# A mixture-of-experts block: second norm, router and dispatch moved into the attention loop, expert regions without a cap

### Which function is being tuned?

```python
x = _ln(hidden_after_attn, ln2_weight, ln2_bias).reshape(-1, H)      # 8192 x 128
probs = jax.nn.softmax(x.astype(jnp.float32) @ router_weight, axis=-1)
top_p, top_i = jax.lax.top_k(probs, TOP_K)                           # 2 of 8 experts
top_p = top_p / jnp.sum(top_p, -1, keepdims=True)
flat_exp = top_i.reshape(-1)
order = jnp.argsort(flat_exp)
...
cap = int(np.ceil(N * TOP_K / N_EXP * CAP_F))                        # 2560
keep = within < cap
slot = jnp.where(keep, sorted_exp * cap + within, N_EXP * cap)
...
act = jax.nn.gelu(jnp.einsum('ech,ehf->ecf', exp_in, moe_w1), approximate=False)
exp_out = jnp.einsum('ecf,efh->ech', act, moe_w2).reshape(N_EXP * cap, H)
weighted = exp_out * padded_probs[:, None].astype(exp_out.dtype)
moe = jnp.zeros((N, H), exp_out.dtype).at[padded_ids].add(weighted)
return hidden_after_attn + moe.reshape(S, B, H)
```

### What does the change do?

The stage `norm_route` is gone. Its work is done inside the attention's loop, on blocks that the loop finished one to five turns before, at the same 512 tokens a turn, with its PSUM in the banks of the scores (`psL`); the loop runs 8 more turns to drain it. Places are worked out for 1024 tokens at a time, and each expert has a region of 8192 rows, so that no row is dropped at the scatter; a table built after the last block lists 71 chunks of 256 rows with their expert, their first row and the token number from which an expert drops rows. The experts follow this table by register loads, each chunk loading its own weights. Outputs are stored, not added, to two halves of `sums`, one for first and one for second choices, and the combine adds the halves on TensorE. The blank rows (now 75,776 rows) are copied from HBM to HBM during the scan, and `sums` is no longer filled.

Constants, blank rows in the scan, and blank rows that the norms no longer write:

```diff
-SLOTS = NE * CAP
+SEAT = 256
+NSEAT = (2 * NT + NE * (SEAT - 1)) // SEAT
+BLANK = 8 * P
+SLOTS = -(-((NE - 1) * NT + NSEAT * SEAT) // BLANK) * BLANK
...
+            rows = t["slots"][0:SLOTS, :].rearrange("(n p r) d -> n p (r d)", p=P, r=8)
+            blank = t["con"][:, CONST_COLS + BLANK_AT:].rearrange("p (k x) -> p k x", k=NBLANK)
+            for k in range(SLOTS // BLANK):
+                sp.dma_start(rows[k], blank[:, k % NBLANK, :]).then_inc(cleared, 16)
             sp.wait_ge(weights_late, 16 * len(later))
+            sp.wait_ge(cleared, 16 * (SLOTS // BLANK))
...
-            sp.wait_ge(blanked, 1)
-            rows = t["slots"][0:SLOTS, :].rearrange("(n p r) d -> n p (r d)", p=P, r=8)
-            n_rows = SLOTS // (P * 8)
-            for k in range(n_rows):
-                sp.dma_start(rows[k], blank[:, k % 5, :, :].rearrange("p r d -> p (r d)")).then_inc(cleared, 16)
-            sums = t["sums"].rearrange("(n p r) d -> n p r d", p=P, r=8)
-            n_sums = (NT + EMPTY) // (P * 8)
-            for k in range(n_sums):
-                sp.dma_start(sums[k], blank[:, 0, :, 0:D]).then_inc(cleared, 16)
-            sp.wait_ge(cleared, 16 * (n_rows + n_sums))
```

The attention's loop (and the end of `norm_route`):

```diff
+                wait(pe, raw_kept, c - 5)
+                wait(pe, back_kept, c - 6)
+                wait(pe, logit_ready, c - 7)
+                wait(pe, ranked, (c - 8) // 2)
                 for r in range(4):
...
+            def turn(c):
+                pe.wait_ge(added, c + 1)
+                wait(pe, turned, min(c + 6, NBLK))
+                wait(pe, raw_kept, c)
+                for j in range(4):
+                    lo = c * BT + j * P
+                    i = nc.tensor.transpose(psT[:, j * P:(j + 1) * P], E.bufA[:, lo:lo + P], E.ident)
+                i.then_inc(raw_made, 1)
...
+            def turn_back(c):
+                pe.wait_ge(normed, c + 1)
...
+                x = rows[c // 2 % RING]
+                for j in range(4):
+                    i = nc.tensor.transpose(psB[:, j * P:(j + 1) * P], x[:, 4 * (c % 2) + j, 0:D], E.ident)
+                i.then_inc(back_made, 1)
...
+            def count(q):
+                pe.wait_ge(picked, q + 1)
...
+                o = psN[:, 0:NE * PER]
+                nc.tensor.matmul(o, E.const("before"), both[:].rearrange("p e t -> p (e t)"), start=True, stop=False)
+                nc.tensor.matmul(o, E.ones, past[:].rearrange("p e t -> p (e t)"), start=False, stop=True).then_inc(counted, 1)
...
-            for n in range(NBLK + 4):
+            for n in range(NBLK + 8):
                 if n < NBLK:
                     score(n)
                 if n + 1 < NBLK:
                     project_in(n + 1)
+                if 0 <= (c := n - 7) < NBLK:
+                    logits(c)
+                if 0 <= (c := n - 5) < NBLK:
+                    turn(c)
+                if 0 <= (c := n - 6) < NBLK:
+                    turn_back(c)
+                if n >= 9 and n % 2 == 1:
+                    count((n - 9) // 2)
                 if 0 <= (c := n - 2) < NBLK:
                     average(c)
                 if 0 <= (c := n - 3) < NBLK:
                     project_out(c)
+            pe.wait_ge(rank_made, 1)
+            pe.wait_ge(late_in, 16)
+            pe.wait_ge(ranked, NBATCH)
+            nc.tensor.matmul(psT, late_col("same"), fin["excl"], start=True, stop=False)
+            nc.tensor.matmul(psT, late_col("beside"), oh[:].rearrange("p e j -> p (e j)"), start=False, stop=False)
+            nc.tensor.matmul(psT.rearrange("p (e j) -> p e j", e=NE), late_col("sooner"),
+                             fin["tot"].unsqueeze(2).to_broadcast([P, NE, TILES]), start=False, stop=True)
+            nc.tensor.matmul(psB[:, 0:NE], E.ones, fin["tot"], start=True, stop=True).then_inc(count_made, 1)
+            pe.wait_ge(limit_made, 1)
+            nc.tensor.matmul(psG[:, 0:NE], E.ones, fin["under"], start=True, stop=True).then_inc(count_made, 1)
...
+            def scatter(n):
+                if not 0 <= n - 9 < 2 * NBATCH:
+                    return
+                q, k = divmod(n - 9, 2)
+                pool.wait_ge(routed, 2 * q + k + 1)
+                for j in range(PER):
+                    pool.indirect_dma_start(t["slots"], bass.IndirectOffsetOnAxis(ap=idx[q % 2][:, k, j:j + 1], axis=0),
+                                            rows[q % RING][:, j, :], None).then_inc(scattered[q % RING], 16)
...
+                    x = by_row(sc[c % 3])[:, at, :]
                     nc.gpsimd.tensor_tensor(x, x, mx[c % 2][:, at].unsqueeze(2).to_broadcast([P, HALF, S]),
                                             ALU.subtract).then_inc(shifted[h], 1)
+                scatter(c)
+            for n in range(NBLK, NBLK + 9):
+                scatter(n)
+            for k in range(RING):
...
+            def keep_raw(c):
+                q = c // 2
+                act.wait_ge(raw_made, c + 1)
+                wait(act, scattered[q % RING], 16 * 2 * PER * (q // RING))
+                nc.scalar.activation(rows[q % RING][:, 4 * (c % 2):4 * (c % 2) + 4, 0:D],
+                                     psT.rearrange("p (j d) -> p j d", j=4), ACT.Identity).then_inc(raw_kept, 1)
...
+                if 0 <= (c := n - 5) < NBLK:
+                    keep_raw(c)
+                if 0 <= (c := n - 6) < NBLK:
+                    keep_back(c)
+                if 0 <= (c := n - 5) < NBLK:
+                    root(c)
+                if n >= 8 and n % 2 == 0:
+                    act.wait_ge(delta_made, (n - 8) // 2 + 1)
+                    nc.scalar.activation(ew[:], ew[:], ACT.Exp).then_inc(ew_ready, 1)
...
+            def measure(c):
+                dve.wait_ge(raw_kept, c + 1)
+                x = rows[c // 2 % RING]
+                for j in range(4):
+                    i = nc.vector.bn_stats(stats[:, j, :], x[:, 4 * (c % 2) + j, 0:D])
+                i.then_inc(stats_made, 1)
...
+                    i = nc.vector.bn_aggr(mv[:, j, :], stats[:, j, :])
...
+            def keep_logits(c):
+                dve.wait_ge(logit_made, c + 1)
+                nc.vector.tensor_tensor(logit[:, 4 * (c % 2):4 * (c % 2) + 4, :],
...
+            def pick(src, best, out):
+                link(nc.vector.tensor_reduce(best[:], src[:], AX_X, ALU.max))
+                tt(key[:], src[:], wide(best), ALU.is_equal)
+                tt(key[:], key[:], row("rev"), ALU.mult)
+                link(nc.vector.tensor_reduce(km[:], key[:], AX_X, ALU.max))
+                tt(out[:], key[:], wide(km), ALU.is_equal)
+            def choose(q):
+                dve.wait_ge(logit_ready, 2 * q + 2)
+                x = rows[q % RING]
+                pick(logit, m1, pick1)
+                nc.vector.tensor_scalar(x[:, :, D + 3], km[:], -1.0, float(NE), ALU.mult, ALU.add)
+                nc.vector.tensor_copy(x[:, :, D], E.const("token")[:, q * PER:(q + 1) * PER])
+                link(nc.vector.scalar_tensor_tensor(rest[:], pick1[:], -BIG, logit[:], ALU.mult, ALU.add))
+                pick(rest, m2, pick2)
+                nc.vector.tensor_tensor(ew[:], m2[:], m1[:], ALU.subtract).then_inc(delta_made, 1)
+                tt(by_tile(both[:]), pick1[:], pick2[:], ALU.add)
+                nc.vector.tensor_copy(oh[:, :, q * PER:(q + 1) * PER], both[:])
+                link(nc.vector.tensor_tensor_scan(upto8[:].rearrange("p e t -> p (e t)"), E.const("next8"),
+                                                  both[:].rearrange("p e t -> p (e t)"), 0.0, ALU.mult, ALU.add))
+                tt(upto8[:], upto8[:], carried[:].unsqueeze(2).to_broadcast([P, NE, PER]), ALU.add)
+                tt(past[:], upto8[:], both[:], ALU.subtract)
+                nc.vector.tensor_copy(carried[:], upto8[:, :, PER - 1]).then_inc(picked, 1)
...
+            def place(q):
+                x = rows[q % RING]
+                dve.wait_ge(counted, q + 1)
...
+                nc.vector.tensor_tensor(rank[:], by_tile(psN[:, 0:NE * PER].rearrange("p (e t) -> p e t", e=NE)), row("region"),
+                                        ALU.add).then_inc(ranked, 1)
+                dve.wait_ge(ranked, q + 1)
+                dve.wait_ge(ew_ready, q + 1)
+                link(nc.vector.tensor_scalar(wsum[:], ew[:], 1.0, None, ALU.add))
+                link(nc.vector.reciprocal(wsum[:], wsum[:]))
+                nc.vector.tensor_copy(x[:, :, D + 1], wsum[:])
+                nc.vector.tensor_tensor(x[:, :, D + 2], ew[:], wsum[:], ALU.mult)
+                for k, pick_k in enumerate((pick1, pick2)):
+                    tt(sel[:], pick_k[:], rank[:], ALU.mult)
+                    link(nc.vector.tensor_reduce(at[:], sel[:], AX_X, ALU.add))
+                    nc.vector.tensor_copy(idx[q % 2][:, k, :], at[:]).then_inc(routed, 1)
+                    dve.wait_ge(routed, 2 * q + k + 1)
...
+            def tabulate():
+                flat = oh[:].rearrange("p e j -> p (e j)")
...
+                        at_h = slice(h * HALF, (h + 1) * HALF)
```

(207 more changed lines are left out.)

491 lines of the change are left out of this document (155 added, 336 removed).

### Where does the old version spend its time?

The page is one execution under the profiler, slowest core; times in us unless marked ns, Lnnn a source line. Parts: engine busy times, 40 slices in busy tenths (PEclk is TensorE's granted clock), DMA queues, the critical chain, the costliest instruction groups (busy, mean ns, idle before and its releaser), DMA issues. The chain is left out here.

```text
span 1559.3 us, 22341 instructions
## 1 busy us (share of the span) xinstructions
PE 1216.0 (78%) x8384; PEld 697.4 (45%) x8384; DVE 1062.5 (68%) x1757; ACT 846.3 (54%) x1146; POOL 777.1 (50%) x670
## 2 busy tenths in 40 slices
PE   5599999999999998866588887555105999999943
PEld 2243434343434333335455555544103777777632
DVE  5599999999999999969466676676301334343413
ACT  3788888888888876529755564433102333323310
POOL 6464646464645150222233232077772888887880
PEclk8799999999999999978679999555556999999985
DMA  6000000000000000029000000011113555555437
GB/s 251 0 1 0 1 0 1 1 0 0 0 0 1 0 0 0 0 109 335 12 3 3 3 4 2 1 49 54 53 54 98 81 83 83 80 81 75 52 33 221
DMA packets 80462, 71.23 MB, mean 46 GB/s; under 512 B 7760, under 2 KB 70640, under 8 KB 79984
## 3 DMA queue, kind: packets, MB, share of 16 engines
q1 hardware_dynamic: 50928, 46.62, 9.7%
q0 software_dynamic: 27136, 19.15, 8.8%
q10 hardware_dynamic: 2304, 4.20, 0.7%
HBM read 28.99 MB, written 40.96 MB: 45 GB/s over the span
## 5 line engine op out<-in xcount | busy, mean ns | idle before, releaser
L743 DVE TENSOR_TENSOR_SCAN g<-a,w 128x1024 f32<-128x1024 f32 x256 | 560.7, 2263 | 13.6 <-ACT a L476 13.0
L347 PE MATMUL yp<-g,diag_cb 128*128 128x512 f32 x1024 | 479.4, 606 | 41.5 <-DVE g L743 40.2
L476 ACT ACTIVATE a<-dt,A 128x1024 f32<-128x1024 f32 x256 | 287.5, 1147 | 107.3 <-DVE g L743 106.9
L347 PEld LDWEIGHTS yp<-g,diag_cb 128*128 128x128 f32 x1024 | 184.0, 190 | 326.0 <-issue 225.7
L1514 POOL DMA_INDIRECT sums<-eyo,etoken x160 | 250.9, 1568 | 46.3 <-issue 42.3
L1461 ACT ACTIVATE ehid<-e_pH 128x512 f32<-128x512 f32 x160 | 95.5, 597 | 213.9 <-PE e_pH L1443 213.9
L1477 DVE TENSOR_SCALAR eyo<-e_pY,eweight 128x128 f32<-128x128 f32 x160 | 45.1, 344 | 187.8 <-DMA sums<-eyo,etoken 134.0
L1326 POOL DMA_INDIRECT slots<-orows,oidx x128 | 123.0, 961 | 95.5 <-DVE oidx L1287 56.7
L577 POOL TENSOR_TENSOR u<-u,tap 128x1024 f32<-128x1024 f32 x42 | 99.1, 2360 | 129.3 <-ACT tap L427 125.4
L1450 PEld LDWEIGHTS e_pY<-w,ehid 128*128 128x128 f32 x1280 | 149.1, 192 | 19.3 <-issue 18.7
L1443 PE MATMUL e_pH<-exT,w 128*128 128x512 f32 x320 | 149.1, 610 | 6.4 <-DVE exT L1469 6.4
(11 more groups left out here) (203 smaller groups left out, 1857.0 us busy)
## 6 DMA issues: line engine op xcount, KB each, us to landing
slots<-blank SPq DMA_DIRECT2D x20, 528.0 KB, 5.7
exr<-slots SPq DMA_DIRECT2D x40, 264.0 KB, 3.0
sums<-blank SPq DMA_DIRECT2D x13, 512.0 KB, 6.8
w<-in_w SPq DMA_DIRECT2D x16, 256.0 KB, 3.4
bufH<-sums SPq DMA_DIRECT2D x8, 512.0 KB, 7.2
out<-cfo ACTq DMA_DIRECT2D x16, 256.0 KB, 3.8
bufH<-in_x SPq DMA_DIRECT2D x1, 3072.0 KB, 16.1
bufX<-in_xT SPq DMA_DIRECT2D x1, 3072.0 KB, 23.0
```

Source lines behind the costliest of these rows:

```text
L347: i = nc.tensor.matmul(yp[h][:, q * CH:(q + 1) * CH], E.diag_cb[:, h, n, :], g_[j % G_RING][:, q * CH:(q + 1) * CH], start=(n == 0), stop= ...
L476: nc.scalar.activation(a[j_ring(g, j)][:], dt[g % 2][:, h, :], ACT.Exp, scale=E.A[:, h, n:n + 1]).then_inc(decay_ready, 1)
L743: nc.vector.tensor_tensor_scan(g_[j % G_RING][:], a[j_ring(g, j)][:], w[:], 0.0, ALU.mult, ALU.add).then_inc(scanned, 1)
```

### How fast was the old version?

| what | value |
|---|---|
| median of 3 runs | 1564.17 us |
| profiled execution, its own time and its span | 1561.2 us, 1559.3 us |
| PE, DVE, ACT, POOL busy | 1216.0, 1062.5, 846.3, 777.1 us |
| second norm's first work, in windows of 20 us | 960 to 980 us |
| last scatter to `slots`, first load of the experts | 1160 to 1180 us, 1182.5 us |
| PE in the experts, first and last busy window | 1180 to 1500 us |

### What happened to the run time?

Run time went down by 3.8%.

The changed kernel takes 1503.08 us (median of 4 runs, 1499.7 to 1509.07) against 1563.74 us for the kernel before in the same runs: a ratio of 0.9617, with a 95% interval of 0.9579 to 0.9655. It is faster by about 61 us; forecast were 94.

A forecast was written before the change was run, and what follows sets the result against it. Three serial stages: attention (VectorE setting the pace after the change), routing ending in GpSimd's scatters, experts bound by TensorE. Attention and routing, norms, experts, combine: 1564 - 82 - 3 - 20 + 11 = 1470 us, range 1420 to 1525.

The forecast's parts named there:

- Attention and routing, 82 us saved: Attention's loop through the scatters: 250 us of turns plus 85 us of remaining scatters, 335 us replacing 418.
- the tail: After the attention's loop: about nine groups of eight GpSimd scatters left, 9 x 9.4 = 85 us, last routing and table underneath.
- Norms, 3 us saved: Norms ahead of the attention: a gain of perhaps 3 us.
- Experts, about 20 us saved at 4.4 us a chunk: Experts: fewer rows cut TensorE time by 36 us, but loads stretch 4.0 us of products to 4.4; about 20 saved.
- Combine, 11 us lost: Final combine: reads twice the bytes and does two products for each transpose, about 11 us lost.
- The way to slower, 5.9 us a chunk: Experts: serial loading makes chunks take 5.9 us, losing about 105 us, kernel near 1575; chance of slower 0.05.

### Why was the prediction right, and where its sum was wrong?

The direction was right and the time lay in the forecast range: 1470 us forecast, 1503.08 measured. **The main cause is the stream of indirect scatters on GpSimd.** In the kernel before, all 128 of them came after the attention, 1.27 us each, 162 us in a row from 1016.3 us on. The forecast had the same mechanism: the routing moves into the attention's loop, the scatters begin in turn 9, and only a tail of them is left behind the loop. The change starts them at 904.8 us, under the attention, and the experts' first load comes 61 us earlier (1121.3 us against 1182.5). With buffers for every batch, in which nothing waits for a scatter to land, the kernel took 1491.94 us; with the scatters alone moved behind the attention's loop, and norm and routing still hidden in it, 1548.09 us, 56 us more. So hiding the chain of norm and routing is the smaller part: from the attention's first projection to the experts' first load it alone took 416.2 us to 396.4, and the scatters started in the loop took that to 342.0. With the whole routing moved behind the loop it took 1566.62 us, against 1561.82 us for the kernel before: the new routing code, as it stands, gains nothing without the overlap. Of the 94 us that were forecast 61 came: attention and routing fell short by 18 us, the norms by 6, the experts by 9 to 18.

Point by point:

- *Attention and routing, 82 us saved: 64.3 measured.* The mechanism was right. Eleven turns with routing were forecast near 17 us each, with VectorE setting the pace; the ten measured from 837.4 us on took 15.7 us on average, 12.8 to 17.2, the last five 16.7 to 16.9. The loop took 234 us to the first scatter behind it (769.4 to 1003.5 us) for 250 forecast. That VectorE sets the pace fits its 82 busy us of the 100 from 900 us on, but TensorE has 79 there and no run tried it. VectorE's timeline for three score transposes of those last turns, with the end of one batch's choice ahead of the first of them:

```profile
926.97 0.38 DVE L1263 COPY r_carried<-r_upto 128x8 f32<-128x8 f32 x1
...
927.83 2.30 DVE L1335 STREAM_TRANSPOSE sc<-psL 128x2048 f32<-128x2048 f32 x1
...
944.51 2.32 DVE L1335 STREAM_TRANSPOSE sc<-psL 128x2048 f32<-128x2048 f32 x1 [2.86 <-PE psL L994]
...
961.17 2.31 DVE L1335 STREAM_TRANSPOSE sc<-psL 128x2048 f32<-128x2048 f32 x1
```

  What was sized wrong is the tail, 112 us to the end of the last scatter, forecast as nine groups of eight scatters at 1.18 us each, 85 us. The 1.18 us came from counting 17 starts in a window; the step is 1.27 us. Ten groups were left, not nine, 101 us, and GpSimd waited twice for 5.1 us on the places of the next batch:

```profile
1028.56 0.96 POOL L1099 DMA_INDIRECT slots<-rows,idx  x1 [5.11 <-DVE idx L1280]
...
1053.64 0.96 POOL L1099 DMA_INDIRECT slots<-rows,idx  x1 [5.13 <-DVE idx L1280]
```

  Buffers for every batch took 11 us off. From the last scatter to the experts' first load there are 6 us, for which the forecast had no term; before there were 4. The loop came out 16 us shorter and the tail 27 us longer than forecast, so that the two misses partly cancelled by luck.
- *Norms, 3 us saved: 3.1 lost*, of which 2 in the scan: its last scan instruction starts 1.9 us later. The blank rows, copied in the scan's first 140 us with the DMA share at 0.80 to 1.00, are the likely reason, which no run tried alone; the norms did not get shorter without them.
- *Experts, about 20 us saved at 4.4 us a chunk: 1.6 in the profiled execution, at 4.62 us.* In the three runs of other variants with the same experts' code the stage took 336 to 338 us at 4.50 us a chunk, so 9 to 11 us may be fairer. The step that failed is the size of the wait for loads, forecast as 0.4 us on 4.0 us of products: each chunk's rows are asked for only after a weight buffer is free, behind two weight loads and 1.34 us of register loads, and landed 2.5 us later, so that TensorE waited for rows 45 times after the first chunk, 51 us in all (87.1 less 35.9), 0.73 us a chunk. With the rows asked for three chunks ahead the kernel took 1460.39 us, 43 us less, at 3.89 us a chunk, which is 4.62 less those 0.73. The saved rows were real, and so was the end: before, the last product started at 1500.2 us and the last store at 1522.2, after at 1458.5 and 1461.7. Most of both was spent on this wait.
- *Combine, 11 us lost: 10.8.* Two products take the place of each transpose, and TensorE is busy for all of 1480 to 1500 us with the DMA share at 0.97; no run tells the products from the doubled bytes. The forecast did not count the clock: TensorE's mean granted clock over this stage was 0.62 before and 0.87 after, so that so close a number may be partly luck.
- *The way to slower, 5.9 us a chunk,* did not come about; the loads in series were the right weak spot, but the wait was 0.73 us a chunk, where that way needs 1.9 (5.9 less the forecast's 4.0 of products).

The Trainium skill says on its page "Perfetto Trace Analysis" (What "DMA-bound" means) that where the track of the engine that issues the DMAs is solid with DMA slices, the time in them goes to the generation of descriptors, not to the movement of data. The trace agrees that the movement of data is not the limit: where the scatters run alone, from 1140 to 1160 us before, GpSimd is busy for 15.12 of 20 us while the DMA share is 0.16.

### What carries over to other kernels?

Before hiding a chain of small operations, look at what its end feeds: here the chain fed a queue of issues longer than itself, and the gain was how much earlier the first issue came, less the gaps opened in the queue. A stage that one engine issues serially should start as soon as its first input exists, with enough buffers that nothing upstream waits for it. A ring of six row buffers is of little use if the queue that fills it blocks on another ring first (43 us here): issue in the order in which the data is needed, with the loads for later chunks ahead of the wait that holds the current one.

### What was not expected of the hardware?

An indirect store that adds in HBM held GpSimd for 1.57 us, one that only stores for 0.96 us (160 and 142 of them). Between the second weight load and the row load, two register loads took SyncE 1.34 us, 0.67 each; the Trainium skill, "DMA: Bandwidth & Descriptors" (Latency and other measured facts), gives about 600 ns as the floor of a `tensor_load`, and if these register loads are such loads, the trace agrees. While 40 MB were copied from HBM to HBM beside the scan, at 324 GB/s and a DMA share of 1.00 from 80 to 120 us, the scan ended only 2 us later than before.
